# Turning the rows of x on VectorE and through DRAM, scores two units at a time, output weight parts in one slot

### What is the reference?

```python
x = x + xattn(layernorm(x), ctx_4096, Wq, bq, Wkv, bkv, Wo, bo)  # 32 heads, 8 KV groups, head size 128
x = x + ffn(layernorm(x), W_base, b_base, lora_A, lora_B, router_W, router_b, domain_prior, active)

def xattn(query, kv, ...):            # HID 512, 128 context rows for each batch
    q = query @ Wq + bq
    k, v = split(kv @ Wkv + bkv)
    attn = softmax(einsum('blkgd,bmkd->bkglm', q, k) / sqrt(128))
    return einsum('bkglm,bmkd->blkgd', attn, v).reshape(B, L, 4096) @ Wo + bo

def ffn(x, ...):
    y = x @ W_base.T + b_base
    z = einsum('bth,erh->bter', x, lora_A[active])
    contribs = einsum('bter,eor->bteo', z, lora_B[active]) * 2
    alpha = softmax(log(prior[active] + 1e-12) + x @ router_W[active].T + router_b[active])
    return y + einsum('bteo,bte->bto', contribs, alpha)
```

### What was edited?

The rows of x are no longer turned by TensorE: VectorE transposes 32 x 32 blocks, four stores and one read through DRAM reorder them, and ScalarE, VectorE and GpSimd read the turned rows from SBUF in block order. One buffer holds the normalised row tile, one the turned blocks, and four hold the rows read back. SyncE has these transfers in its queue between the spills. Scores of two units are issued together in every odd slot. All four output weight parts of the next group are split in the slot before the boundary. In the last slots, the turn of za always comes behind base_low, and the LoRA product behind the output projection.

```diff
-TURNS = {9: 0, 12: 1, 15: 2, 18: 3}
+SPLITS = {9: 0, 12: 1, 14: 2, 17: 3}
+NORMS = {5: 0, 6: 1, 8: 2, 9: 3, 11: 4, 12: 5, 13: 6, 14: 7}
...
-            norm_x = sb("norm_x", [P, 2, HID], within=first)
-            xt = sb("xt", [P, 2, C, P], within=first)
+            norm_x = sb("norm_x", [P, HID], within=first)
+            x_32 = sb("x_32", [P, C, C, BLK], within=first)
+            xt_raw = sb("xt_raw", [P, 4, C, C, BLK], within=first)
...
+        def scored_in(u):
+            return [v for v in (u + 3, u + 4) if unit(v)] if u % 2 else []
...
+            def swap_x(j):
+                kept = x_kept[j, :, :, :]
+                sp.wait_ge(x_turned, j + 1)
+                for a in range(H):
+                    rows = slice(a * BLK, (a + 1) * BLK)
+                    sp.dma_start(kept[:, a, :].rearrange("(c j) x -> j c x", c=H),
+                                 x_32[rows, :, :, :].rearrange("j c k i -> j c (k i)")).then_inc(x_out, 16)
+            def read_x(j):
+                if j >= 4:
+                    sp.wait_ge(xlo_stored, 3 * (j // 2 - 1))
+                sp.wait_ge(x_out, 16 * H * (j + 1))
+                sp.dma_start(xt_raw[:, j % 4, :, :, :].rearrange("p a k i -> p a (k i)"),
+                             x_kept[j, :, :, :]).then_inc(xt_in[j], 16)
...
-            for m in range(4, B):
-                spill_v(m)
+            spill_v(4)
             load_wk(2)
             load_wk(3)
             sp.wait_ge(ctx_lo_late, 4)
-            for n in range(B, EARLY_JOBS):
+            for n in range(5, EARLY_JOBS):
...
-                if 12 <= n < 12 + H:
-                    load_q(0, n - 12)
+                if n in NORMS:
+                    swap_x(NORMS[n])
+                if n - 1 in NORMS:
+                    read_x(NORMS[n - 1])
+                if 16 <= n < 16 + H:
+                    load_q(0, n - 16)
...
 # GpSimd
-                if w == 0 and 1 <= g < G:
-                    low_o(g, 2)
-                    low_o(g, 3)
+                if w == 7 and 0 <= g < G - 1:
+                    for h in range(H):
+                        low_o(g + 1, h)
                 for g_, i in slot_products(u):
...
-                if w == 7 and -1 <= g < G - 1:
-                    for h in range(2 if g >= 0 else H):
-                        low_o(g + 1, h)
+                if u == -1:
+                    for h in range(H):
+                        low_o(0, h)
...
 # ScalarE
-                if n in TURNS:
-                    store_xt(2 * TURNS[n])
-                    store_xt(2 * TURNS[n] + 1)
-                if n - 1 in TURNS:
-                    split_x(TURNS[n - 1])
+                if n in SPLITS:
+                    split_x(SPLITS[n])
...
-                if w == 0 and 1 <= g < G:
-                    high_o(g, 2)
-                    high_o(g, 3)
                 if unit(u + 3):
                     exps(u + 3)
...
+                if w == 7 and 0 <= g < G - 1:
+                    for h in range(H):
+                        high_o(g + 1, h)
                 if unit(u + 1):
                     store_ot(u + 1)
...
 # VectorE
             def first_norm(j):
-                if j >= 2:
-                    dve.wait_ge(rows_turned, j - 1)
-                row_norm(norm_x[:, j % 2, :], j, ROWS[j], j // 2 + 1)
+                if j:
+                    dve.wait_ge(x_turned, j)
+                row_norm(norm_x[:, :], j, ROWS[j], j // 2 + 1)
+                dve.wait_ge(rows_normed, j + 1)
+                if j:
+                    dve.wait_ge(x_out, 16 * H * j)
+                nc.vector.transpose(x_32[:, :, :, :].rearrange("p c k i -> p k c i"),
+                                    norm_x[:, :].rearrange("p (k c j) -> p k c j", k=C, c=C)).then_inc(x_turned, 1)
...
 # TensorE
-                if n in TURNS:
-                    first_turn(2 * TURNS[n])
-                    first_turn(2 * TURNS[n] + 1)
...
-                if unit(u + 3):
-                    scores(u + 3)
+                for v in scored_in(u):
+                    scores(v)
                 if mix is not None:
                     base_high(mix)
-                    if unit(u + 3):
-                        turn_za(mix)
                     if turn is not None and u >= UNITS:
                         turn_x2(turn)
                     base_low(mix)
-                    if not unit(u + 3):
-                        turn_za(mix)
+                    turn_za(mix)
...
                     attend(u + 1)
-                if mix is not None:
-                    lora_out(mix)
                 if turn is not None and u < UNITS:
                     turn_x2(turn)
                 if unit(u) and not projects_first(u):
                     project(u)
+                if mix is not None:
+                    lora_out(mix)
```

More of the change, by code:

```diff
@@ L67 @@
 BLK = P // 4
+BO_SLOTS = [1, 2, 3, 4, 5, 6, 9, 10]
 PAIR = {"a": 0, "b": 1}
@@ L209, in build @@
         vlo_kept = nc.dram_tensor("vlo_kept", (G, P, B, P), F32, kind="Internal").ap()
+        x_kept = nc.dram_tensor("x_kept", (B, P, C, P), F32, kind="Internal").ap()
         pt_kept = nc.dram_tensor("pt_kept", (2, P, H, P), F32, kind="Internal").ap()
@@ L244, in build @@
             "stats_done", "aggr_done", "eps_added", "rstd_done", "rows_normed"))
-        rows_turned, xt_stored, xt_summed = sem("rows_turned"), sem("xt_stored"), sem("xt_summed")
+        rows_turned, xt_summed, x_turned = sem("rows_turned"), sem("xt_summed"), sem("x_turned")
+        x_out, xt_in = sem("x_out"), [sem(f"xt_in{j}") for j in range(B)]
         xhi_stored, xlo_stored = sem("xhi_stored"), sem("xlo_stored")
@@ L281, in unit, with pt_early @@
             return 0 <= u < UNITS
+        def scored_in(u):
+            return [v for v in (u + 3, u + 4) if unit(v)] if u % 2 else []
+        def pt_early(t):
+            return t != 1 and t <= LAST + 2
         def projects_first(u):
@@ L289, in by_head, with blocks_of @@
             return raw.rearrange("p a h i -> p h a i")
+        xt = [by_head(xt_raw[:, j % 4, :, :, :]) for j in range(B)]
+        def blocks_of(tile):
+            return tile.rearrange("p c (a i) -> p c a i", a=H)
         def heads(pt):
@@ L523, in x_low @@
                 pool.wait_ge(xhi_stored, 3 * i + 1)
-                minus(xn_lo[:, 0:2, :, cols], xt[:, 0, :, :].rearrange("p (k c) n -> p k c n", k=2),
-                      xn_hi[:, 0:2, :, cols].bitcast(F32)).then_inc(xlo_stored, 1)
+                for k in range(2):
+                    ins = minus(blocks_of(xn_lo[:, k, :, cols]), xt[2 * i][:, 2 * k:2 * k + 2, :, :],
+                                blocks_of(xn_hi[:, k, :, cols].bitcast(F32)))
+                ins.then_inc(xlo_stored, 1)
                 pool.wait_ge(xhi_stored, 3 * i + 2)
-                minus(xn_lo[:, 2, :, cols], xt[:, 1, 2:4, :], xn_hi[:, 2, :, cols].bitcast(F32)).then_inc(xlo_stored, 1)
+                minus(blocks_of(xn_lo[:, 2, :, cols]), xt[2 * i + 1][:, 2:4, :, :],
+                      blocks_of(xn_hi[:, 2, :, cols].bitcast(F32))).then_inc(xlo_stored, 1)
                 pool.wait_ge(xhi_stored, 3 * i + 3)
@@ L607, in _ @@
                         low_q(n)
-                if w == 7 and -1 <= g < G - 1:
-                    for h in range(2 if g >= 0 else H):
-                        low_o(g + 1, h)
[L611 to L615, removed]
+                if u == -1:
+                    for h in range(H):
+                        low_o(0, h)
+                if u in BO_SLOTS:
+                    add_bo(BO_SLOTS.index(u))
+                if u == LAST:
+                    for c in range(C):
+                        base_low_part(c)
                 if LAST <= u < UNITS:
@@ L659, in store_k @@
                                      bias=bias_k[:, m // 2:m // 2 + 1]).then_inc(k_stored, 1)
-            def store_xt(j):
-                act.wait_ge(rows_turned, j + 1)
-                if j >= 2:
-                    act.wait_ge(xlo_stored, 3 * (j // 2))
-                copy(xt[:, j % 2, :, :], qx_ps[:, j % 2, :].rearrange("p (c n) -> p c n", c=C)).then_inc(xt_stored, 1)
             def split_x(i):
                 cols = slice(i * P, (i + 1) * P)
-                act.wait_ge(xt_stored, 2 * i + 2)
-                copy(xn_hi[:, 0:2, :, cols], xt[:, 0, :, :].rearrange("p (k c) n -> p k c n", k=2)).then_inc(xhi_stored, 1)
-                copy(xn_hi[:, 2, :, cols], xt[:, 1, 2:4, :]).then_inc(xhi_stored, 1)
+                act.wait_ge(xt_in[2 * i], 16)
+                for k in range(2):
+                    ins = copy(blocks_of(xn_hi[:, k, :, cols]), xt[2 * i][:, 2 * k:2 * k + 2, :, :])
+                ins.then_inc(xhi_stored, 1)
+                act.wait_ge(xt_in[2 * i + 1], 16)
+                copy(blocks_of(xn_hi[:, 2, :, cols]), xt[2 * i + 1][:, 2:4, :, :]).then_inc(xhi_stored, 1)
                 act.wait_ge(xt_summed, 4 * i + 4)
@@ L779, in turn_x2 @@
             def turn_x2(b):
-                act.wait_ge(rows_turned, B + b + 1)
```

(48 more changed lines are left out.)

### What does the profiler show before the change?

How to read it: one execution, slowest core, us unless ns; L and a number is a source line. 1 busy time by engine, 2 the same in 40 slices (tenths; PEclk the granted TensorE clock), 3 DMA queues, 4 the chain that set the end, 5 groups by cost and what they waited for, 6 DMA issues and landing times.

```text
span 606.4 us, 9035 instructions
## 1 busy us (share of the span) xinstructions
PE 583.8 (96%) x2822; PEld 479.2 (79%) x2822; DVE 385.2 (64%) x671; ACT 323.6 (53%) x971; POOL 255.7 (42%) x276
## 2 busy tenths in 40 slices
PE   7999999989998999999999999999999999888996
PEld 6888888878886888788788878887887888666775
DVE  3465511466776677667666767766677667777854
ACT  5254566465746655564656476566645655633321
POOL 2357677353746262434525153633345200621221
PEclk9999999989998999999999999999999999899999
DMA  8965665466544544464465446545644445422310
GB/s 292 341 201 158 197 190 186 125 188 207 161 136 138 144 142 115 139 181 115 139 156 144 145 114 185 145 112 147 177 115 141 117 114 139 126 51 53 97 44 35
DMA packets 86606, 88.74 MB, mean 146 GB/s; under 512 B 8720, under 2 KB 59920, under 8 KB 86560
## 3 DMA queue, kind: packets, MB, share of 16 engines
q1 hardware_dynamic: 86560, 88.17, 49.7%
HBM read 56.68 MB, written 31.46 MB: 145 GB/s over the span
## 4 chain that ended last, share of the span: by engine, by line
PE 75%; DVE 8%; POOL 7%; ACT 5%; issue 3%; DMA 1%; SPq 0%; ACTq 0%; DVEq 0%
PE out_ps L1209 24%; PE score_ps L1184 7%; POOL wo_lo L493 6%; PE qx_ps L1113 4%; PE qx_ps L1115 4%; PE qx_ps L1114 4%; PE att_ps L1113 3%; PE att_ps L1115 3%; PE att_ps L1114 3%; PE qy_ps L1113 3%; PE qy_ps L1115 2%; PE qy_ps L1114 2%; ACT prob L719 2%; PE score_ps L1113 2%; PE score_ps L1114 2%
## 5 line engine op out<-in xcount | busy, mean ns | idle before, releaser
L719 ACT ACTIVATE prob<-score_ps,neg_max 128x128 f32<-128x128 f32 x256 | 90.5, 365 | 141.9 <-DVE neg_max L929 141.9
L493 POOL TENSOR_TENSOR wq_lo<-sum_q,wq_hi 128x256 fp32r<-128x256 f32 x64 | 49.9, 786 | 163.4 <-ACT wq_hi L628 163.2
L1209 PE MATMUL out_ps<-wo_hi,ot_hi 128*128 128x512 f32 x256 | 103.6, 405 | 5.0 <-POOL wo_lo L493 4.7
L1209 PE MATMUL out_ps<-wo_hi,ot_lo 128*128 128x512 f32 x256 | 100.8, 394 | 0.0
L1209 PE MATMUL out_ps<-wo_lo,ot_hi 128*128 128x512 f32 x256 | 100.1, 391 | 0.0
L870 DVE TENSOR_TENSOR pt_lo<-pt_raw,pt_hi 128x512 fp32r<-128x512 f32 x64 | 54.6, 854 | 19.0 <-ACT pt_hi L628 18.5
L1209 PEld LDWEIGHTS out_ps<-wo_hi,ot_hi 128*128 128x128 f32 x256 | 48.3, 189 | 21.4 <-POOL wo_lo L493 11.0
L732 ACT ACTIVATE ot_hi<-att_ps,bias_v 128x512 fp32r<-128x512 f32 x64 | 44.9, 701 | 34.2 <-PE att_ps L1115 34.1
L493 POOL TENSOR_TENSOR wq_lo<-raw_q,wq_hi 128x256 fp32r<-128x256 f32 x48 | 38.5, 807 | 57.8 <-ACT wq_hi L628 57.8
L1209 PEld LDWEIGHTS out_ps<-wo_hi,ot_lo 128*128 128x128 f32 x256 | 48.3, 189 | 11.4
L1209 PEld LDWEIGHTS out_ps<-wo_lo,ot_hi 128*128 128x128 f32 x256 | 48.5, 189 | 10.1
(11 more groups left out here) (182 smaller groups left out, 1256.1 us busy)
## 6 DMA issues: line engine op xcount, KB each, us to landing
pt_kept<-turned SPq DMA_DIRECT2D x256, 64.0 KB, 1.8
pt_raw<-pt_kept SPq DMA_DIRECT2D x64, 256.0 KB, 2.7
raw_q<-in_wq SPq DMA_DIRECT2D x32, 256.0 KB, 3.5
raw_o<-in_wo SPq DMA_DIRECT2D x32, 256.0 KB, 3.5
vhi_kept<-vst_hi SPq DMA_DIRECT2D x16, 256.0 KB, 3.2
vlo_kept<-vst_lo SPq DMA_DIRECT2D x16, 256.0 KB, 3.2
k_kept<-kst SPq DMA_DIRECT2D x16, 256.0 KB, 3.1
ctx_raw<-in_ctx_t SPq DMA_DIRECT2D x8, 256.0 KB, 5.2
```

Source lines behind the costliest of these rows:

```text
L493: return nc.gpsimd.tensor_tensor(dst, a, b, ALU.subtract)
L719: last = nc.scalar.activation(prob[:, h, :], score_ps[:, par, h * P:(h + 1) * P], ACT.Exp, bias=neg_max[:, par, h:h + 1], accum_out=exp_su ...
L1209: ins = nc.tensor.matmul(out_ps[:, :], s[:, par, cols], m[:, h, :], start=(h == 0 and i == 0), stop=(h == H - 1 and i == 2))
```

### What were the times without the change?

| | |
|---|---|
| median of 3 runs | 607.66 us (607.61 to 608.68) |
| profiled execution, its span | 608.34 us, 606.4 us |
| TensorE (PE) busy | 583.8 us, 96% of the span |
| VectorE, ScalarE, GpSimd busy | 385.2, 323.6, 255.7 us |
| mean granted TensorE clock | 0.991 |
| chain that ended last | PE 75%, DVE 8%, POOL 7%, ACT 5% |
| transposes of norm_x on PE, line 1144 | 32 records, 272 ns each |
| block transposes of probabilities, DVE line 950 | 64, 711 ns each |
| low parts wo_lo, POOL line 493 | 32, 1397 ns each |

### What was expected?

TensorE was taken to bound the kernel, busy for all 71.5 us of the projection stage. The sum was 607.7 - 3.4 (transposes) - 4.2 (weight parts) - 0.5 (score pairs) + 0.8 (tail) = 600.4 us, range 597.0 to 605.0.

### What happened to the run time?

Slower: a run takes 1.9% more time than it did.

The changed kernel took 619.07 us (median; four runs from 616.57 to 622.12) against 607.63 us before. The ratio is 1.0187, with a 95% interval from 1.0125 to 1.025: slower, where 600.4 us were forecast. The profiled execution took 616.57 us. TensorE's mean granted clock was 0.976 in both runs at 622 us and 0.986 and 0.982 in the two at 616.6; why it differed no trace shows.

The account below looks back on a forecast made before the run.

Parts of the forecast that it names:

- Taking 32 transposes off TensorE gains 3.4 us: Stage of key and value projections: four batches of eight transposes leave TensorE's queue, each worth about 0.85 us, 3.4 us gained.
- A turn takes about 4.5 us, falls behind, and the four banks and the late use of the last rows absorb it: Projection stage: turns at about 4.5 us against 2.6 us per job fall behind several us; banks and late use absorb this.
- strongest way to slower: Projection stage: DRAM trips in SyncE's queue hold back spills and VectorE, all four banks fill, near 610 us; slower 0.10.
- Splitting the four output weight parts earlier gains 4.2 us: Slot before the group boundary: GpSimd starts some 3 us earlier; 4.2 of TensorE's 4.7 us waiting for wo_lo gained.
- Scores in pairs gain 0.5 us: Scores: pairs remove switches, but eight passes take 1.05 us like the transposes, with no gap seen; 0.5 us gained.
- The new order of the tail loses 0.8 us: Tail: za_stack's 4.5 us wait looks recoverable, but moves to the next row's transposes, and za turns later; 0.8 us lost.

### Why was the prediction wrong?

The forecast was 600.4 us, faster, and 619.07 us were measured. **The main cause is the new turning of x's rows, and in it the trip through DRAM.** Put alone into the kernel before, the new turning made it take 615.49 us against 608.39; with TensorE's transposes put back and the rest of the change kept, the kernel took 610.17 us, and TensorE waited no more in the stage of the projections, where it had waited 8.8 us. With the trip alone left out, and the block transposes kept, that stage took 83.9 us in place of 90.5, though VectorE then had a new wait for GpSimd.

- **Taking 32 transposes off TensorE gains 3.4 us.** The price was about right and the gain was offset: the stage of the projections went from 81.5 to 90.5 us, because TensorE found no free bank three times (3.8, 2.8 and 2.0 us) and ran 15 matmuls at half clock after two of these waits.
- **A turn takes about 4.5 us, falls behind, and the four banks and the late use of the last rows absorb it.** This is the step that failed. The pace was nearly right: eight block transposes began from 31.82 to 67.09 us, 5.0 us apart. But the rows are not used late: the query products that read them come last, yet ScalarE's split of them stands among the copies that empty the banks. It needs two rows and their sums, which VectorE makes only behind a later row's transpose, which in turn waits for the stores of the row before that one. The prediction compared the trip's pace with the bank's slack, and did not follow who waits for its result in whose queue. Its own strongest way to slower named this outcome, full banks, with 10 us of loss, where the stage came out 12.4 us above the forecast (78.1 us); it was given too little weight.
- **What helped against this wait, and what did not.** A second block buffer took 4.9 us off the stage and gave 613.16 us. With the split moved to later places in ScalarE's queue, and the last rows and sums later on VectorE, the waits for banks vanished, but 8.4 us of waiting for query weights and 3.0 us for a value's low part came instead; the kernel took 620.67 us. There the last sums were done 10.1 us later than before, and the split, in its new place, began another 5.7 us after them. So both the pace of the turns and the places in the queues count, and how much of the rest each carries stays open.
- **Splitting the four output weight parts earlier gains 4.2 us.** The waits for them fell by 3.1 us, from 4.7 to 1.6, in the right direction and somewhat less. At the same time waits for the probabilities' low parts rose from 2.5 to 4.6 us; which part of the change did that no run shows.
- **Scores in pairs gain 0.5 us.** Two steady slots took 14.16 us before and 14.15 us after, so no gain shows there. From the first to the 57th value product 5.4 us were gained, at the groups' boundaries; which of the two parts brought it was not tried apart. Both, with a few smaller moves but with the old turning and the old tail, gave 605.62 us, 0.36% faster than before.
- **The new order of the tail loses 0.8 us.** The mechanism was right and the size was not: the wait moved to the normalised rows (0.7 to 9.1 us), and putting the old order back gained 4.9 us by the ratios, of which the traces show 3.3 us in the last stretch. The prediction had also not seen that TensorE would sit idle for 2.5 us (1.5 us before) in front of the first feed-forward product, which waits for the low part of the chosen LoRA weights, after which 7 matmuls ran at half clock.

The block transpose itself is cheap, 0.71 us for 128 x 512. The Trainium skill, page "VectorE: DVE Perf Modes", section "The three transpose paths", says that VectorE's transpose yields separate 32 x 32 blocks and no full 128 x 128 transpose. By that rule something else has to move the blocks; here four stores and one read per row did. A turn's 5.0 us are therefore mostly something else: from the third block transpose to the fourth 5.4 us passed (40.92 to 46.34 us), of which the transpose took 0.7 us, SyncE's issuing of the four stores 2.35 us (from 41.66 us), and the wait for the last of them to land the rest.

Each of the trip's stores landed 2.0 us after its issue and each read 3.0 us (medians). The Trainium skill, page "DMA: Bandwidth & Descriptors", section "Anatomy of one DMA — SWDGE (gpsimd) path", gives a fixed part of about 2.0 us for one transfer on the path that GpSimd issues, whatever its size. These transfers were issued by SyncE, and 64 KB landing in 2.0 us is in line with it. With one buffer, issue and landing of one row's stores have to pass before the next row can be turned.

### What carries over to other kernels?

Work taken off the busiest engine pays only if what replaces it is ready in time: follow the new result to its consumers, each in its own in-order queue, and ask what stands behind that wait. A trip through DRAM with a single buffer has a pace of its own (here 5 us a row); set it against the pace of the stage that it feeds. Here a second buffer shortened it and helped, while moving its wait to a later place in a queue took it off one engine and put another wait on the next. A bundle of changes should be timed in its parts: here one part was worth 0.36% and two others cost 1.25% and 0.8%.

### What was not expected of the hardware?

TensorE's granted clock fell to half (0.50, which is 1.2 in place of 2.4 GHz) after quite short waits: after 3.84 us without work (six matmuls at a pitch of 0.43 us from 63.11 us), after a wait of 1.96 us (eight from 72.45 us, once three had run at full clock), and after 2.48 us in the tail (from 540.24 us), but not after one of 2.84 us (at 50.21 us). The slow stretch behind such a wait cost up to another 1.6 us here (eight matmuls, 0.2 us each).
